# Attention: written-out loop over pairs of groups, both tiles' sums in one PSUM bank, four score banks

## The edit

The loop over pairs of groups becomes straight code on every engine, with all numbers constant. The sums of both tiles of a unit stand side by side in one bank, and one ScalarE copy of 256 columns (`keep_sums`) takes both after the second is complete. The bank set free is a fourth score bank: scores and closings go round four banks, and the waits on `reduced` start from 4. The diff, without its context where that says nothing:

```diff
@@ -1006,14 +1006,14 @@
     top = [take(GQ * TOPK) for _ in range(4)]
     own = [spare(GQ * CPT) for _ in range(4)]
     own_dropped = [take(GQ) for _ in range(4)]
-    ot = [spare(P) for _ in ORDER]
+    ot_pair = [spare(2 * P) for _ in range(SEQ_TILES // 2)]
     inverse = [take(4 * GQ) for _ in range(CLOSES)]
     o_staged = [spare(SEQ_TILES * GQ * HD) for _ in range(2)]
     neg_one = take(GQ)
     key_aug = m.key_aug
 
-    score_bank, back_bank, turn_bank = m.banks[0:3], m.banks[3:5], m.banks[5]
-    sums = [m.banks[6 + i][:, 0:P] for i in range(2)]
+    score_bank, back_bank, turn_bank, sums_bank = m.banks[0:4], m.banks[4:6], m.banks[6], m.banks[7]
+    AHEAD = len(score_bank)
 
     staged_in, v_in, stored = ([s(f"d_{name}{p}") for p in range(2)] for name in ("staged", "v_in", "stored"))
     top_turned, top_kept = s("d_top_turned"), s("d_top_kept")
@@ -1039,7 +1039,7 @@
     def last_bank(i, h):
         return ((h + 1) * (i + 1) * P - 1) // N
     RING = SC + CLOSES
-    assert RING % 3 == 0 and BK % PROBS == 0 and BK % 2 == 0
+    assert BK % PROBS == 0 and BK % 2 == 0
     PAIR = 2 * SEQ_TILES
 
     class Step:
@@ -1075,12 +1075,11 @@
 
     def bank_of_score(st, number):
 
-        closes = 0 if is_first(st.g) else min((st.at + 1) // 2, CLOSES)
-        return (score_at[st.at] + number + closes) % 3
+        return ring_of_score(st, number) % AHEAD
 
     def closed_bank(g, place):
 
-        return ((0 if isinstance(g, int) and g == GROUPS else score_at[2 * place + 1]) + place) % 3
+        return ring_of_close(g, place) % AHEAD
 
     def stages(t, u):
 
@@ -1095,7 +1094,7 @@
         for first in range(0, len(tiles), BURST):
             at = min((first + BURST + 1.7) / (len(tiles) + 1.5), 0.985)
             backs.append((at, ("burst", tiles[first:first + BURST], 0)))
-        backs += [(f, ("sums", st, 0)) for f, st in zip((0.05, 0.12), end)]
+        backs += [(0.05, ("sums", st, 0)) for st in end[1:]]
         if closing(t, u)[0]:
             scores.insert(front[0].i + 1 if front else 0, ("close", None, 0))
 
@@ -1117,22 +1116,14 @@
             places += [(f, ("turn_k", Step(t, 2 * u + 4), half)) for f, half in ((0.55, 0), (0.9, 1))]
         return [x for _, x in sorted(places, key=lambda x: x[0])]
 
-    def over_units(eng, body, seq=None, per=0):
+    def over_units(body):
 
 
         for u in range(4):
             body(0, u)
-        if seq:
-            seq.settle()
-        with eng.Fori(0, GROUPS // 2 - 1) as t:
-            if seq:
-                seq.enter(t, per)
+        for t in range(GROUPS // 2):
             for u in range(4, SEQ_TILES + 4):
                 body(t, u)
-        if seq:
-            seq.leave(GROUPS // 2 - 1)
-        for u in range(4, SEQ_TILES + 4):
-            body(GROUPS // 2 - 1, u)
 
     with nc.Block() as block:
         @block.sync
@@ -1145,14 +1136,14 @@
                 sp.dma_start(v_staged[p], m.arena[:, ds(g * (SEQ_TILES * 32) + V_AT, SEQ_TILES * 32)]).then_inc(v_in[p], 16)
 
             def store(g, p):
-                sp.wait_ge(reduced, ring_of_close(g + 1, CLOSES - 1) + 4)
+                sp.wait_ge(reduced, ring_of_close(g + 1, CLOSES - 1) + 1 + AHEAD)
                 sp.dma_start(m.arena[:, ds(g * (SEQ_TILES * GQ * HD) + O_AT, SEQ_TILES * GQ * HD)], o_staged[p]).then_inc(stored[p], 16)
 
             for p in range(2):
                 load_rows(p, p)
                 load_v(p, p)
             load_last_weights(sp, m, dram)
-            with sp.Fori(0, GROUPS // 2 - 1) as t:
+            for t in range(GROUPS // 2 - 1):
                 for p in range(2):
                     sp.wait_ge(top_turned, t * 2 * TT + (p + 1) * TT)
                     load_rows(t * 2 + (2 + p), p)
@@ -1242,22 +1233,23 @@
                 for st, j in tiles:
                     u = back_at[st.at] + j
                     if j == 0:
-                        pe.wait_ge(ot_ready, st.n + 1)
+                        if st.n >= 2:
+                            pe.wait_ge(ot_ready, st.n // 2)
                         if st.at == 0:
                             pe.wait_ge(v_in[st.p], st.q * 16 + 16)
                     for h in range(GQ):
-                        last = pe.matmul(sums[st.k % 2][32 * h:32 * h + 32, :], v_staged[st.p][:, j * 32:(j + 1) * 32],
+                        last = pe.matmul(sums_bank[32 * h:32 * h + 32, st.k % 2 * P:(st.k % 2 + 1) * P], v_staged[st.p][:, j * 32:(j + 1) * 32],
                                          probs[u % PROBS][:, h * P:(h + 1) * P], start=j == 0, stop=j == st.i, tile_position=(0, 32 * h))
                     last.then_inc(summed, 1)
 
             def close(t, u):
                 steps, g, place = closing(t, u)
                 ring = ring_of_close(g, place)
-                pe.wait_ge(ot_ready, steps[-1].n + 3)
+                pe.wait_ge(ot_ready, steps[-1].n // 2 + 1)
                 pe.wait_ge(reduced, ring + 1)
                 bank = score_bank[closed_bank(g, place)]
                 for n, st in enumerate(steps):
-                    last = pe.transpose(bank[:, n * P:(n + 1) * P], ot[st.slot], m.ident)
+                    last = pe.transpose(bank[:, n * P:(n + 1) * P], ot_pair[st.slot // 2][:, st.slot % 2 * P:(st.slot % 2 + 1) * P], m.ident)
                 last.then_inc(scored, 1)
 
             def body(t, u):
@@ -1284,12 +1276,11 @@
             turn_k(0, 0, 0, 1, False)
             for k in range(2):
                 turn_q(Step(0, k))
-            over_units(pe, body)
+            over_units(body)
 
         @block.scalar
         def _(act):
             act.sem_inc(probs_ready, 2)
-            act.sem_inc(ot_ready, 2)
 
             def keep_k(g, p, half):
                 act.wait_ge(top_turned, g * TT + (half + 1))
@@ -1311,7 +1302,7 @@
 
             def keep_sums(st):
                 act.wait_ge(summed, st.g * BK + (back_at[st.at + 1] + PROBS))
-                act.activation(ot[st.slot], sums[st.k % 2], ACT.Copy).then_inc(ot_ready, 1)
+                act.activation(ot_pair[st.slot // 2], sums_bank[:, 0:2 * P], ACT.Copy).then_inc(ot_ready, 1)
 
             def body(t, u):
                 for stage, st, n in schedule(t, u):
@@ -1330,12 +1321,12 @@
                 keep_k(0, 0, half)
             for k in range(2):
                 keep_q(Step(0, k))
-            over_units(act, body)
+            over_units(body)
 
         @block.vector
         def _(dve):
             dve.memset(staged[0].rearrange("p (v r) -> p v r", r=WIDE)[:, :, ROWS:WIDE], 0.0).then_inc(gaps_blank[0], 1)
-            dve.sem_inc(reduced, 3)
+            dve.sem_inc(reduced, AHEAD)
             dve.wait_ge(w_blank, 1)
 
             def finish(t, u):
@@ -1380,7 +1371,7 @@
                                       axis=AXX, op=ALU.max).then_inc(reduced, 1)
 
                 def best(h):
-                    dve.wait_ge(reduced, ring_of_score(front, last_bank(i, h) + 1) + 3)
+                    dve.wait_ge(reduced, ring_of_score(front, last_bank(i, h) + 1) + AHEAD)
                     dve.sem_inc(m.turnstile, 1)
                     dve_seq.mark(dve.max(out=tp[:, h * TOPK:(h + 1) * TOPK], in_=chunks(cm, h)))
 
@@ -1390,7 +1381,7 @@
                 if i < 2:
                     for number in range(i + 1):
                         peak(number)
-                    dve.wait_ge(reduced, ring_of_score(front, i + 1) + 3)
+                    dve.wait_ge(reduced, ring_of_score(front, i + 1) + AHEAD)
                     dve.sem_inc(top_ready, 1)
                     dve.sem_inc(mask_ready, 1)
                     return
@@ -1436,7 +1427,7 @@
                 for st in front[1:]:
                     choose(st)
 
-            over_units(dve, body, dve_seq, 2 * CLOSES + 2 * (SEQ_TILES - 2) * (2 * GQ + 1))
+            over_units(body)
 
         @block.gpsimd
         def _(pool):
@@ -1468,7 +1459,7 @@
                 for st in stages(t, u)[0]:
                     mask_parts(st)
 
-            over_units(pool, body)
+            over_units(body)
 
 
 def load_last_weights(sp, m, dram):
```

## What the kernel has to compute

```python
scores = jnp.einsum('bhqd,bhkd->bhqk', q, k) / math.sqrt(HEAD_DIM)
masked = jnp.where(causal[None, None], scores, NEG)
...
chunk_max = padded.reshape(b, N_HEADS, s, n_chunks, CHUNK).max(axis=-1)     # chunks of 16 keys
_, topk_idx = jax.lax.top_k(chunk_max, k_top)                               # 8 chunks per query
...
init_mask = k_pos < INIT_BUDGET                                             # first 128 keys
recent_mask = k_pos > q_pos - RECENT_BUDGET                                 # last 128 keys
allowed = causal[None, None] & (tok_mask | init_mask[None, None] | recent_mask[None, None])
final = jnp.where(allowed, scores, NEG)
attn = jax.nn.softmax(final, axis=-1)
out = jnp.einsum('bhqk,bhkd->bhqd', attn, v)
```

## Baseline

| | before |
|---|---|
| median of 3 runs | 1460.43 us (1456.79 to 1461.99) |
| the profiled execution | 1461.08 us, span 1459.3 us |
| mean granted TensorE clock | 0.936 |
| TensorE matmuls busy | 1277.0 us (88%) |
| VectorE busy | 967.9 us (66%) |
| ScalarE busy | 809.2 us (55%) |
| GpSimd busy | 345.1 us (24%) |

### Profiler output for the unedited kernel

The page is one execution under the profiler, slowest core; times in us unless marked ns, Lnnn a source line. Parts: engine busy times, 40 slices in busy tenths (PEclk is TensorE's granted clock), DMA queues, the critical chain, the costliest instruction groups (busy, mean ns, idle before and its releaser), DMA issues. The chain is left out here.

```text
span 1459.3 us, 33504 instructions
## 1 busy us (share of the span) xinstructions
PE 1277.0 (88%) x10398; PEld 707.8 (49%) x10494; DVE 967.9 (66%) x3106; ACT 809.2 (55%) x1541; POOL 345.1 (24%) x877
## 2 busy tenths in 40 slices
PE   8957999999998798499899898998989989987995
PEld 3423444444343455255555554555555555543553
DVE  5885656656473244578878787887878878852553
ACT  2524725535250465277667676776767767772553
POOL 3430000000000333222212122222222222211665
PEclk9985999999999899589999999999999999998996
DMA  9400000000000154511110111110111101002221
GB/s 320 174 28 16 1 1 0 0 0 0 0 1 1 33 81 81 105 16 27 28 27 11 20 27 28 27 26 8 23 29 27 27 12 22 9 9 58 58 80 43
DMA packets 145019, 54.05 MB, mean 37 GB/s; under 512 B 133516, under 2 KB 135692, under 8 KB 144192
## 3 DMA queue, kind: packets, MB, share of 16 engines
q1 hardware_dynamic: 144832, 51.74, 15.3%
HBM read 29.19 MB, written 12.06 MB: 28 GB/s over the span
## 5 line engine op out<-in xcount | busy, mean ns | idle before, releaser
L1310 ACT ACTIVATE arena<-bank 128x512 f32<-128x512 f32 x576 | 337.4, 606 | 194.8 <-PE bank L1230 104.9
L1371 DVE TENSOR_REDUCE arena<-bank 128x32 f32<-128x512 f32 x528 | 339.3, 679 | 96.7 <-PE bank L1217 63.2
L1217 PE MATMUL bank<-arena 96*128 96x512 f16 (+3 forms) x832 | 233.7, 330 | 28.0 <-issue 19.4
L1230 PE MATMUL bank<-arena 113*128 113x512 f16 x576 | 222.0, 395 | 9.6 <-ACT arena L1310 6.2
L1249 PE MATMUL bank<-arena 128*32 128x128 f32 x4608 | 167.2, 279 | 16.0 <-ACT arena L1310 15.8
L1463 POOL TENSOR_SCALAR arena<-arena 128x128 bf16<-128x128 bf16 x384 | 143.3, 373 | 148.4 <-DVE arena L1426 127.2
L585 PE MATMUL bank<-arena 128*128 128x512 f16 (+1 forms) x704 | 171.4, 387 | 0.0
L1249 PEld LDWEIGHTS bank<-arena 128*32 128x32 f32 x4608 | 115.3, 110 | 51.6 <-ACT arena L1310 28.8
L597 PE MATMUL bank<-arena 128*128 128x512 f16 (+1 forms) x528 | 118.5, 387 | 3.0 <-ACT arena L657 3.0
L1217 PEld LDWEIGHTS bank<-arena 96*128 96x128 f16 x832 | 78.2, 99 | 88.4 <-issue 34.0
L1457 POOL TENSOR_TENSOR arena<-arena 128x4 f16<-128x4 f32 x128 | 27.4, 214 | 383.2 <-DVEq L1406 363.2
(11 more groups left out here) (175 smaller groups left out, 2015.4 us busy)
## 6 DMA issues: line engine op xcount, KB each, us to landing
arena<-arena SPq DMA_DIRECT2D x32, 256.0 KB, 2.7
arena<-qk_rows SPq DMA_DIRECT2D x16, 480.0 KB, 5.8
qk_rows<-arena SPq DMA_DIRECT2D x16, 384.0 KB, 3.6
arena<-in_x SPq DMA_DIRECT2D x4, 1024.0 KB, 11.9
out<-arena SPq DMA_DIRECT2D x16, 256.0 KB, 2.1
arena<-in_down_qT SPq DMA_DIRECT2D x1, 2816.0 KB, 26.6
arena<-in_up_qT SPq DMA_DIRECT2D x1, 2752.0 KB, 19.3
arena<-in_gate_qT SPq DMA_DIRECT2D x1, 2752.0 KB, 32.0
```

What stands on the lines that cost most here:

```text
L1217: last = pe.matmul(bank[:, at:at + k1 - k0], query_aug[st.slot][0:WIDE, h * P:(h + 1) * P], key_aug[st.p][0:WIDE, k0:k1], start=True, stop ...
L1230: last = pe.matmul(bank[:, :], key_aug[st.p][0:KROWS, j * P:(j + 1) * P], query_aug[st.slot][0:KROWS, :], start=True, stop=not extra)
L1310: act.activation(probs[u % PROBS], back_bank[u % 2][:, :], ACT.Exp, scale=float(HD) ** -0.5).then_inc(probs_ready, 1)
L1371: dve.tensor_reduce(out=cm[:, number * per:(number + 1) * per], in_=score_bank[bank_of_score(front, number)][:, :].rearrange("p (c d) -> p ...
```

## Measured

Faster: a run takes 2.9% less time than it did.

The changed kernel took 1417.72 us (median of 4 runs, 1412.65 to 1418.04), the kernel before 1458.94 us: a ratio of 0.9708 with a 95% interval of 0.9678 to 0.9737, so 41 us less. The profiled execution took 1412.65 us (span 1410.9 us) and was the fastest of the four; the others took 1417.52 to 1418.04.

A forecast was written before the change was run, and what follows sets the result against it. TensorE was taken as the attention's pacer, its stream broken at every loop return. Savings of 29 (returns), 2 (copy) and 5 (bank) sum to 36 us, from 1458.94 us before; predicted 1425 us, range 1412 to 1438.

The forecast's parts named there:

- The returns to the loop's top: In the attention, each return to the loop's top costs 4.8 us; writing the loop out removes six, 29 us.
- TensorE's gap of 3.3 us: At a loop return in the attention: 3.3 us of the 4.8, the rest refilling the pipeline at a lower clock.
- No new wait in place of the returns: In the attention, straight code as long as a pass runs without a gap, so none was expected instead.
- The paired copy: On ScalarE, one copy of perhaps 0.4 us replaces two of 280 ns in 64 units; worth 1 to 3 us.
- The fourth score bank: Absorbs about a fifth of some 25 us that TensorE's weight loads wait for VectorE's reduction in the attention: 5 us.
- The other side that the prediction named: Straight code fetched late on all engines, weighting stalling TensorE 0.5 us in each of 64 units: 1467 us; slower given 0.04.

## Afterwards

### Why the prediction was right, and where its sum was off

I predicted 1425 us in a range of 1412 to 1438, and 1417.72 us was measured (0.9708 of before, 0.9678 to 0.9737). The main cause of the 41 us is the loop: with the loop over pairs of groups written out and nothing else changed, the kernel took 1423.93 us (0.9744 of before), 37 to 38 us less. Within the attention it is 37.5 us less by the key copies, the time from the first to the last copy of turned keys in a trace; ScalarE makes two such copies a group, which also give the length of each group. The sum of three terms was 29 + 2 + 5 = 36 us.

**The returns to the loop's top: right in kind, too small by a quarter.** I put them at 4.8 us each, 29 us for six, from stretches of 6 us that look alike, in which a group between two returns seemed to take 42 us. Read from the starts of one copy per group it took 41.5, so a return cost 5.4 us on average (45.8 to 47.8 us for a group with one), 32 us for six. On top of that every group inside the loop was 0.4 us longer than in straight code (41.5 against 41.1), 5 us over the loop, a cost that the sum left out. It comes with TensorE's loop: with TensorE alone in a loop groups without a return took 41.5 us, with VectorE alone 41.1. A loop's semaphore waits and addresses come from registers there; that these are the cause fits, but no run shows it. The waits of the weight loads don't: those for nothing visible grew from 12.9 to 23.5 us, but those for the exponents fell from 49.0 to 29.5.

**What a return consists of.** The prediction took TensorE's gap of 3.3 us as the stop and gave the rest of the 4.8 to refilling at a lower clock. VectorE was away longer: with only VectorE in a loop its return left it idle 5.2 us, and that alone brought the time back to 1461.31 us; with only TensorE in a loop it was 1456.27 us. At a return of the kernel before, VectorE resumed after 5.08 us, 1.2 us behind the end of the two score products it was to reduce (817.77 + 0.60, and 819.55). The lower clock behind the stop comes on top. After the first return shown here the granted clock in six microseconds was 0.72, after the next 0.61 and then 0.83 (the level of 1.2 GHz for part of them, 2.4 GHz before):

```profile
724.00:730.00 6.00, 2.61 (x56) 1.68 (x54) 2.71 (x17) 1.73 (x3) 2.61 (x8) 1.00 0.03 10
730.00:736.00 6.00, 5.54 (x35) 2.85 (x39) 3.71 (x8) 3.81 (x9) 0.00 (x0) 0.72 0.02 5
...
812.00:818.00 6.00, 2.25 (x49) 1.45 (x41) 2.11 (x15) 1.19 (x2) 2.08 (x7) 1.00 0.03 8
818.00:824.00 6.00, 5.01 (x24) 2.52 (x23) 4.03 (x8) 3.86 (x9) 0.00 (x0) 0.61 0.01 4
824.00:830.00 6.00, 5.94 (x80) 3.87 (x80) 3.56 (x19) 3.23 (x7) 0.49 (x2) 0.83 0.01 4
```

These lines are the kernel before; the first of each block begins with the engines stopping at a return. At the lower level TensorE spent 3.4 us after the first (0.28 x 6 / 0.5) and 6.7 us after the second (0.56 x 6 / 0.5), and their groups took 45.9 and 47.8 us. All six returns were followed by such a stretch, two by one of 3.4 us (groups of 45.9 and 45.8) and four by one twice as long (46.4 to 47.8). What a return costs without it, one return shows with only TensorE in a loop:

```profile
900.00:906.00 6.00, 2.63 (x39) 1.78 (x38) 2.15 (x15) 1.42 (x3) 1.71 (x5) 1.00 0.02 5
906.00:912.00 6.00, 5.87 (x58) 3.08 (x60) 4.94 (x12) 5.00 (x12) 0.00 (x0) 1.00 0.02 4
```

The clock stayed at 1.00, and this group took 44.5 us, 3.0 more than its neighbours; the other five of that kernel took 45.4 to 47.3. So where TensorE alone loops, up to 2.8 us of a return go with the lower clock behind the stop; how the 5.4 us of the kernel before divide was not measured. In the changed kernel the clock is 1.00 from 621 us to the end of the steady part.

**No new wait in place of the returns: right.** The prediction expected straight code to run without gaps of its own. TensorE's matmuls have no wait put down to nothing between 700 and 1200 us in the changed kernel, and each group there takes 41.0 us.

**The paired copy: 1 to 3 us expected, 0.5 measured.** The copy takes 378 ns instead of twice 272 (medians of the whole trace), some 11 us less of ScalarE in 64 units; with it and three score banks the kernel took 1422.86 us, beside 1423.93 without it. The reason given for the small price, that ScalarE waits more than it works, was wrong: from 700 to 1200 us it was busy for 345 us of 500, and TensorE waited for its exponents again and again. Why the saved time of ScalarE still brings so little was not traced. The copy matters because it frees the bank.

**The fourth score bank: 5 us expected, 4.0 measured** by the key copies between kernels with three and with four score banks (609.0 and 605.0 us), 5 by their medians and 6 by their ratios. The size was right, in part by luck. The bank was to absorb a fifth of the time in which the weight loads of the scores wait for VectorE's reduction. It absorbed nearly all of it, as the waits from 616 to 1250 us show, first with three banks and then with four:

```profile
PEld bank L1208 <- DVE arena L1362: 20.4, 96, 1.4
```

```profile
PEld bank L1208 <- DVE arena L1362: 0.6, 2, 0.5
```

The time fell by a fifth of that, while other waits grew: those of the weight loads for ScalarE's copies of turned queries from 18.6 to 24.4 us, for exponents from 40.7 and 21.6 to 42.5 and 25.0. And 2.3 of the 4.0 us lie in the first group, part of which may be the clock.

**The other side that the prediction named did not come.** It was that the weighting stalls at every unit, since its copy now waits for both tiles, and that straight code is fetched late, 1467 us in all. That figure doesn't follow from its terms: 1424 + 64 x 0.5 is 1456, which leaves 1.8 us for each of six late fetches. The copy that must wait for both tiles waited once, for 1.0 us. The order of the schedule fits that: the sums go into TensorE's queue before the next unit's first product.

So 29 + 2 + 5 should have been 37.5 + 0.5 + 4.0 = 42.0, all by the key copies. The step that was mis-sized was the first term, by 8.5 us: a ruler of 6 us for a difference of 5, and the steady cost of the loop, which no comparison of looped groups with one another can show.

### What to carry to other kernels

An engine's return to the top of a long loop body stopped it for several microseconds here (TensorE 3.2, VectorE 5.2), and in a pipeline of engines each of which follows another closely one engine's stop is everyone's: write such a loop out on all of the closely coupled engines, since one that stays brings nearly the whole cost back (1456 us with TensorE's, 1461 with VectorE's, 1461 with all). ScalarE's and GpSimd's cost only 3 us together. Bodies of up to 256 instructions on VectorE returned for 0.6 us or less, and of up to 1024 on TensorE with no stop of the matmuls, so a short loop may stay. When a bank is freed, try it at each stage that lacks one, and again with the schedule's lead changed (how many items ahead of VectorE's pace a score product is asked for): in the attention the bank was worth 4 us with the scores and 3.5 more with the masked scores, and no lead instead of one item then took off another 11 us there (7 us of the whole kernel, which came to 1395.17 us).

### What the runs showed of the hardware that was not expected

- The cost of a return depends on the body's length. VectorE, with memsets in the body: 0.4 to 0.6 us with 32 to 256, 3.0 to 3.3 with 512 and 1024, 6.2 to 6.6 with 768, and with 384, 480 and 544 two stops, 3.0 to 3.2 us at the return and 1.2 to 2.2 at most 37 memsets later. TensorE: not visible with up to 1024 instructions, 1.5 to 1.9 us with 1920, 2200 and 3072, and 3.2 to 3.6 in the attention, whose pair of groups has some 2000 matmuls and weight loads (2308 in 100 us, a pair taking 88). A looping engine also brings its code in again: with only TensorE in a loop one instruction queue moved 1.56 MB instead of 1.28, with only VectorE the other 0.61 instead of 0.45. The Trainium skill, page "Runtime: NRT & Kernel Launch", section "Instruction fetch mechanics", says that a taken branch to code outside of the two-page window that the engine holds forces a fetch before execution goes on, and gives room for 512 instructions on most engines and 2048 on TensorE, refilled in blocks of 256. The traces agree in kind: the queues that bring instructions moved less with the loop written out (1.73 MB instead of 2.31). The sizes are no safe body length, which the page doesn't claim either: VectorE paid at 384 and 480 and TensorE at 1920 instructions, below them. Between 256 and 384, and between 1024 and 1920, nothing was run.
- Why VectorE's return took 5.2 us in the attention and 3.0 to 6.6 us alone, by no simple rule of length, stays open; so does how much of it is several engines fetching at once.
- VectorE alone at a standstill for 5 us costs TensorE over 6 (groups of 47.3 to 47.6 us beside 41.1). Every one of these six returns was followed by 6.8 us at 1.2 GHz.
